# Self-attention scores on quarters of the array in two PSUM banks, and two pieces of TensorE work moved

### Which function is being tuned?

```python
# x: 32 sequences x 64 tokens x 128;  ctx: the same shape
def layer(x, ctx, mask):
    x = x + self_attention(layernorm(x))       # 8 heads of 64, causal
    x = x + cross_attention(layernorm(x), ctx, mask)   # 16 heads of 8, exp(log_C)*tanh(score)
    x = x + experts(layernorm(x))              # 8 experts, top 2, silu(gate) * up
    return x

def self_attention(tokens):                    # wq, wk, wv: (8, 128, 64)
    t = tokens * rsqrt(mean(tokens**2) + eps) * rms_w
    q, k, v = (einsum('bnd,hde->bhne', t, w) for w in (wq, wk, wv))
    score = einsum('bhie,bhje->bhij', q, k) * 64 ** -0.5
    attn = softmax(where(causal_mask, -max, score))
    out = einsum('bhij,bhje->bhie', attn, v) * sigmoid(t @ w_gates)
    return einsum('bhne,hed->bnd', out, wo)
```

### Which lines change?

The keys are kept as they come from the projection, without zeros, in one ScalarE copy; the VectorE copy and the GpSimd zeroing go. The scores of each head, pair and sequence become a product of their own over 64 rows, on a quarter of the array. The two heads of a pair, and so the row halves, write to different banks: the former fourth `quad` bank and `sw`. The mask is added by four products. The maximum and the shift read both banks. In the TensorE list of a step the cross scores move behind the output projection, and the values' projection moves ahead of the weighed cross values. Two waits are new: the scores for an old tile's tanh, and the cross scores for the shift of tile i.

```diff
-        kbd = several("kbd", [P, NJ, 2, 2, S])
+        k_sb = several("k_sb", [P, NJ, P])
...
+        five = stack.enter_context(nc.psum_tensor("five", [P, 5, 512], F32))
+        quad = five[:, 0:4]
+        sw_bank = five[:, 4]
...
-        s_ps = sw_bank.rearrange("p (h k) -> p h k", h=H)
+        s_ps = five[:, 3:5, 0:256].rearrange("p a (j k) -> p a j k", j=NJ)
...
             def scores(t):
...
+                after(pe, k_ready, t)
                 after(pe, shifted, t - 1)
                 after(pe, x1_ready, t - 2)
+                after(pe, tanh_ready, t - 3)
                 for j in range(NJ):
+                    for a in range(2):
+                        for b in range(2):
+                            rows, cols = slice(a * 64, a * 64 + 64), slice(b * S, (b + 1) * S)
+                            mm(s_ps[cols, a, j], qT_sb[t % BUFS][rows, j, cols],
+                               k_sb[t % BUFS][rows, j, cols], start=(j == 0), stop=False,
+                               skip_group_check=True)
+                for a in range(2):
                     for b in range(2):
-                        mm(sw_bank[b * S:(b + 1) * S, j * P:(j + 1) * P],
-                           qT_sb[t % BUFS][:, j, b * S:(b + 1) * S],
-                           kbd[t % BUFS][:, j, b].rearrange("p a k -> p (a k)"), start=(j == 0),
-                           stop=False, skip_group_check=True)
-                mm(s_ps, ident_b, causal_b.unsqueeze(1).broadcast_to([P, H, S]), start=False,
-                   skip_group_check=True).then_inc(s_done, 1)
+                        rows, cols = slice(a * 64, a * 64 + 64), slice(b * S, (b + 1) * S)
+                        ins = mm(s_ps[cols, a], ident_b[rows, rows],
+                                 causal_b[rows].unsqueeze(1).broadcast_to([S, NJ, S]),
+                                 start=False, skip_group_check=True)
+                ins.then_inc(s_done, 1)
...
             def cross_scores(t):
...
+                after(pe, shifted, last(t + 2))
...
# TensorE's step
+                if has(i, 1):
+                    project_o(i - 1)
                 if has(i, 2):
                     cross_scores(i - 2)
-                if has(i, 1):
-                    project_o(i - 1)
...
+                if has(i, 0):
+                    project_v(i)
                 if has(i, 2):
                     cross_attend(i - 2)
                 if pair_at(i, 5):
                     rank(i - 5)
-                if has(i, 0):
-                    project_v(i)
...
# ScalarE
             def evacuate_k(t):
-                if t < BUFS:
-                    act.wait_ge(kbd_zeroed, t + 1)
                 after(act, k_done, t)
-                copy(kbd[t % BUFS][64:128, :, :, 1], k_ps[64:128]).then_inc(k1_ready, 1)
+                copy(k_sb[t % BUFS], k_ps).then_inc(k_ready, 1)
...
# VectorE
-            def evacuate(t):
-                if t < BUFS:
-                    dve.wait_ge(kbd_zeroed, t + 1)
-                after(dve, k_done, t)
-                nc.vector.tensor_copy(kbd[t % BUFS][0:64, :, :, 0], k_ps[0:64]).then_inc(k0_ready, 1)
```

More of the change, by code:

```diff
@@ L213, in decoder_layer @@
         slot_i = several("slot_i", [P, 2 * TOPK], I32, n=2)
-        quad = stack.enter_context(nc.psum_tensor("quad", [P, 4, 512], F32))
+        five = stack.enter_context(nc.psum_tensor("five", [P, 5, 512], F32))
+        quad = five[:, 0:4]
         qp_bank, v_bank = quad[:, 0], quad[:, 1]
-        ko_bank, sw_bank, turn_bank, few_bank = [
+        sw_bank = five[:, 4]
+        ko_bank, turn_bank, few_bank = [
             stack.enter_context(nc.psum_tensor(f"{n}_bank", [P, 512], F32))[:, :]
-            for n in ("ko", "sw", "turn", "few")]
+            for n in ("ko", "turn", "few")]
         xs_ps = quad[:, :, 0:HG * S]
         qk_ps = qp_bank.rearrange("p (j t) -> p j t", j=NJ)
-        k_ps = ko_bank.rearrange("p (j b k) -> p j b k", j=NJ, b=2)
+        k_ps = ko_bank.rearrange("p (j t) -> p j t", j=NJ)
         oT_ps = ko_bank.rearrange("p (j t) -> p j t", j=NJ)
         v_ps = v_bank.rearrange("p (b j e) -> p b j e", b=2, j=NJ)
-        s_ps = sw_bank.rearrange("p (h k) -> p h k", h=H)
+        s_ps = five[:, 3:5, 0:256].rearrange("p a (j k) -> p a j k", j=NJ)
         ca_ps = quad[:, 2, 0:HH * 2 * XC].rearrange("p (h b c) -> p h b c", h=HH, b=2)
@@ L240, in decoder_layer @@
         l_ctx, l_ctxT = sem("l_ctx"), sem("l_ctxT")
-        kbd_zeroed, zeroed, bcst_ready, xscale_ready, valid_ready = (
-            sem("kbd_zeroed"), sem("zeroed"), sem("bcst_ready"),
+        zeroed, bcst_ready, xscale_ready, valid_ready = (
+            sem("zeroed"), sem("bcst_ready"),
             sem("xscale_ready"), sem("valid_ready"))
@@ L250, in decoder_layer @@
         q_done, k_done, v_done, gate_done = sem("q_done"), sem("k_done"), sem("v_done"), sem("gate_done")
-        qT_ready, k0_ready, k1_ready, v_ready = (
-            sem("qT_ready"), sem("k0_ready"), sem("k1_ready"), sem("v_ready"))
+        qT_ready, k_ready, v_ready = sem("qT_ready"), sem("k_ready"), sem("v_ready")
         egate_ready, s_done, max_ready, shifted, probs_ready = (
@@ L469, in project_k @@
                 after(pe, tT_ready, t)
-                after(pe, k0_ready, t - 1)
-                after(pe, k1_ready, t - 1)
+                after(pe, k_ready, t - 1)
                 after(pe, oT_ready, t - 2)
@@ L512, in scores @@
                 after(pe, qT_ready, t)
-                after(pe, k0_ready, t)
-                after(pe, k1_ready, t)
+                after(pe, k_ready, t)
                 after(pe, shifted, t - 1)
                 after(pe, x1_ready, t - 2)
+                after(pe, tanh_ready, t - 3)
                 for j in range(NJ):
-                    for b in range(2):
-                        mm(sw_bank[b * S:(b + 1) * S, j * P:(j + 1) * P],
-                           qT_sb[t % BUFS][:, j, b * S:(b + 1) * S],
-                           kbd[t % BUFS][:, j, b].rearrange("p a k -> p (a k)"), start=(j == 0),
-                           stop=False, skip_group_check=True)
-                mm(s_ps, ident_b, causal_b.unsqueeze(1).broadcast_to([P, H, S]), start=False,
-                   skip_group_check=True).then_inc(s_done, 1)
+                    for a in range(2):
[5 more added lines that the diff above has]
+                for a in range(2):
+                    for b in range(2):
+                        rows, cols = slice(a * 64, a * 64 + 64), slice(b * S, (b + 1) * S)
[3 more added lines that the diff above has]
+                ins.then_inc(s_done, 1)
             def turn_p(t):
@@ L542, in attend @@
                 after(pe, v_ready, t)
-                after(pe, k0_ready, last(t + 1))
-                after(pe, k1_ready, last(t + 1))
+                after(pe, k_ready, last(t + 1))
                 if not has(t + 1, 0):
@@ L701, in step @@
                 if i == 0:
-                    keep_warm(2, quad[:, 3])
+                    keep_warm(2, quad[:, 2])
                 if has(i, 0):
@@ L1148, in normalize @@
                                         ALU.subtract, ALU.mult).then_inc(t_ready, 1)
-            def evacuate(t):
-                if t < BUFS:
-                    dve.wait_ge(kbd_zeroed, t + 1)
-                after(dve, k_done, t)
-                nc.vector.tensor_copy(kbd[t % BUFS][0:64, :, :, 0], k_ps[0:64]).then_inc(k0_ready, 1)
             def row_max(t):
                 after(dve, s_done, t)
-                nc.vector.tensor_reduce(rowmax[t % BUFS], s_ps, AX_X, ALU.max).then_inc(max_ready, 1)
+                nc.vector.tensor_reduce(rowmax[t % BUFS].rearrange("p (a j) -> p a j", a=2), s_ps,
+                                        AX_X, ALU.max).then_inc(max_ready, 1)
             def shift(t):
                 after(dve, max_ready, t)
-                nc.vector.tensor_tensor(probs[t % BUFS], s_ps, rowmax[t % BUFS].unsqueeze(2).broadcast_to([P, H, S]),
-                                        ALU.subtract).then_inc(shifted, 1)
+                nc.vector.tensor_tensor(
+                    probs[t % BUFS].rearrange("p (j a) k -> p a j k", a=2), s_ps,
+                    rowmax[t % BUFS].rearrange("p (a j) -> p a j", a=2).unsqueeze(3).broadcast_to(
+                        [P, 2, NJ, S]), ALU.subtract).then_inc(shifted, 1)
             def sum_probs(t):
@@ L1448, in step @@
                     cross_weigh(i - 3)
-                if has(i, 0):
-                    evacuate(i)
                 if has(i, 4):
@@ L1620, in _ @@
             x1_variance(13)
-            evacuate(15)
             cross_invert(12)
@@ L1842, in power @@
                 nc.gpsimd.tensor_tensor(dst, src, half[:, 0:dst.shape[1]], ALU.pow).then_inc(semaphore, 1)
-            for k in range(BUFS):
-                ins = nc.gpsimd.memset(kbd[k].rearrange("p j b a k -> p (j b a k)"), 0.0)
-                ins.then_inc(kbd_zeroed, 1)
             for k in range(2):
```

### What does the profiler show before the change?

One profiled execution on the slowest core, in us unless ns is written; L12 is line 12 of the kernel. 1 busy time (PEld: TensorE's weight loads), 2 busy tenths in 40 slices (PEclk: granted clock), 3 DMA queues, 4 the chain that ended last, 5 costly groups with the idle time before them and its releaser, 6 DMA issues.

```text
span 276.9 us, 8586 instructions
## 1 busy us (share of the span) xinstructions
PE 245.6 (89%) x2818; PEld 182.2 (66%) x2818; DVE 192.8 (70%) x809; ACT 164.5 (59%) x347; POOL 130.6 (47%) x187
## 2 busy tenths in 40 slices
PE   7899999999999999999999977597998999999400
PEld 2777887877878888888788765354565666666300
DVE  2667678889889889888898888646753544444316
ACT  2445776676677577577577555459655477776200
POOL 5042321332455555564464575545565755555600
PEclk9999999999999999999999999559999999999855
DMA  7996999400000000000000000121233223221067
GB/s 237 305 431 245 376 391 394 166 4 2 2 11 23 12 12 23 12 12 22 12 12 22 23 22 13 43 66 51 70 87 89 59 65 79 81 75 39 16 203 252
DMA packets 18617, 28.10 MB, mean 102 GB/s; under 512 B 3070, under 2 KB 13057, under 8 KB 18192
## 3 DMA queue, kind: packets, MB, share of 16 engines
q1 hardware_dynamic: 15008, 21.85, 23.8%
q0 software_dynamic: 2272, 4.27, 4.6%
q10 hardware_dynamic: 1296, 1.45, 1.5%
HBM read 13.13 MB, written 14.89 MB: 101 GB/s over the span
## 4 chain that ended last, share of the span: by engine, by line
PE 80%; DVE 6%; issue 5%; DMA 4%; ACT 2%; POOL 1%; ACTq 0%; DVEq 0%; POOLq 0%
PE quad L452 33%; PE sw_bank L452 18%; PE ko_bank L452 11%; PE few_bank L452 6%; PE quad L535 3%; PE quad L783 3%; DMA y_all<-results 2%; PE ko_bank L763 2%; PE turn_bank L463 1%; DVE res_all L1835 1%; DMA x_all<-in_x 1%; POOL results L1943 1%; PE turn_bank L635 1%; PE few_bank L573 1%; DMA results<-y_sb,meta 1%
## 5 line engine op out<-in xcount | busy, mean ns | idle before, releaser
L1842 POOL TENSOR_TENSOR rstd<-var,cst 128x1 f32<-128x1 f32 (+1 forms) x32 | 25.3, 790 | 81.0 <-DVE var L1244 56.1
L1943 POOL DMA_INDIRECT results<-y_sb,meta x39 | 37.9, 971 | 27.5 <-DVE y_sb L1604 13.6
L1902 POOL DMA_INDIRECT slots<-pay,slot_i x32 | 33.4, 1044 | 11.8 <-issue 6.5
L452 PE MATMUL quad<-guT_sb,gT_sb 128*128 x52 | 27.6, 612 | 0.2 <-issue 0.2
L452 PE MATMUL quad<-downT_sb,hT_sb 128*128 x156 | 24.5, 280 | 1.8 <-DVE y_sb L1604 1.3
L452 PEld LDWEIGHTS quad<-downT_sb,hT_sb 128*128 128x128 f32 x156 | 20.8, 191 | 6.1 <-issue 6.0
L1034 ACT ACTIVATE gT_sb<-ko_bank,small_sb 128x128 f32<-128x128 f32 x39 | 17.8, 457 | 7.8 <-PE ko_bank L763 7.2
L1588 DVE TENSOR_TENSOR hid<-jsilu,quad 128x256 f32<-128x256 f32 x26 | 10.9, 420 | 16.5 <-ACT jsilu L1023 16.4
L783 PEld LDWEIGHTS quad<-cst,hid 128*128 128x128 f32 x78 | 10.4, 141 | 17.6 <-issue 10.8
L966 ACT ACTIVATE etanh<-quad,xscale 128x1024 f32<-128x1024 f32 x16 | 17.8, 1113 | 5.0 <-PE quad L452 3.5
L918 ACT ACTIVATE v_sb<-quad 128x512 f32<-128x512 f32 x16 | 9.6, 597 | 17.3 <-PE quad L452 17.3
(11 more groups left out here) (156 smaller groups left out, 628.0 us busy)
## 6 DMA issues: line engine op xcount, KB each, us to landing
slots<-empty_sb SPq DMA_DIRECT2D x16, 528.0 KB, 6.8
g_sb<-slots SPq DMA_DIRECT2D x39, 66.0 KB, 1.9
guT_sb<-in_guT SPq DMA_DIRECT2D x1, 2048.0 KB, 12.6
ctxT_all<-in_ctxT SPq DMA_DIRECT2D x1, 1024.0 KB, 9.3
downT_sb<-in_downT SPq DMA_DIRECT2D x1, 1024.0 KB, 14.7
y_all<-results SPq DMA_DIRECT2D x3, 256.0 KB, 4.8
y_all<-results ACTq DMA_DIRECT2D x3, 256.0 KB, 5.5
out_y<-res_all SPq DMA_DIRECT2D x3, 256.0 KB, 2.9
```

Of the source, the lines that this page charges most:

```text
L452: return pe.matmul(o, lhsT=l, rhs=r, start=start, stop=stop, **kw)
L1842: nc.gpsimd.tensor_tensor(dst, src, half[:, 0:dst.shape[1]], ALU.pow).then_inc(semaphore, 1)
L1902: nc.gpsimd.indirect_dma_start(slots, bass.IndirectOffsetOnAxis(slot_i[k][:, c:c + 1], 0), pay[k][:, c // TOPK, c % TOPK, :], None, bounds ...
L1943: nc.gpsimd.indirect_dma_start(results, bass.IndirectOffsetOnAxis(meta[k][:, 1:2].bitcast(I32), 0), y_sb[k][:, :], None, bounds_check=TOPK ...
```

### How long did it take before?

| | |
|---|---|
| time, median of three | 279.07 us |
| profiled execution, its own time | 278.67 us |
| span in the profile | 276.9 us |
| TensorE products busy (PE) | 245.6 us, 89% |
| TensorE weight loads busy (PEld) | 182.2 us, 66% |
| VectorE (DVE) | 192.8 us, 70% |
| ScalarE (ACT) | 164.5 us, 59% |
| GpSimd (POOL) | 130.6 us, 47% |

### Did it help?

Change in run time: +5.6%.

The changed kernel took 296.77 us (median of ten, 292.59 to 299.94) against 279.27 us for the kernel before (median of ten, 278.45 to 282.91). The ratio is 1.0559, 95% interval 1.0499 to 1.0618: slower. The forecast was 272.6 us, between 268.5 and 277.5. The profiled execution took 296.31 us, with a span of 294.3 us. A few executions with a lower clock are in the medians and left out of the ratio.

What follows compares the result with a forecast made beforehand. TensorE, busy 59.92 of 60 us from 48 to 108 us, was taken as the bound. From 279.07 us, 8 us saved at scores and mask and 1.5 us given back for the moves made 272.6 us, between 268.5 and 277.5.

Steps and rivals of the forecast that it cites:

- The two moves cost no work; they take away slack; I give back 1.5 us: TensorE's step order: output projection may wait 0.2 to 0.4 us for the shift every second tile; 1.5 us lost in all.
- VectorE has slack: In the stage from 48 to 108 us, VectorE is busy only 53.22 of 60 us.
- The later cross scores push tanh and exp, but the values' projection fills that time: In TensorE's step: moved cross scores delay ScalarE's tanh and exp, but the values' projection covers the delay; no separate size.
- Scores at about 0.6 us, 0.5 us less a tile with the mask: Self scores on array quarters: 1.03 to about 0.6 us; mask 0.39 to about 0.3; 0.5 us less a tile.
- 16 tiles make 8 us: Over the tile steps: the 0.5 us saved a tile at scores and mask, for 16 tiles, gives 8 us.
- The step of 10.4 us that I took for the pace: TensorE's time for a tile, about 10.4 us, read from output projection at 98.07 to the next at 108.52.
- The strongest way to the other side: Scores' 32 loads run one behind the other, saving nothing; waits for shift and exp take 3 us: 282; no own chance.

### Why was the prediction wrong?

**The main cause.** The cross scores were moved behind the output projection, right in front of the key and query projections. Tanh reads the four banks of the cross scores, and the query projection writes the first of them. Before, the output projection and the key projection, 1.9 us of work, lay between the two, and covered tanh, which ends 1.9 us after the cross scores start. After the move only the key projection, 0.9 us, lies between, and TensorE stands 0.54 us in each step: the slot from the key projection's start to the query projection's went from 0.90 to 1.44 us. With both moves made in the old kernel and nothing else changed, it took 299.19 us against 278.73; with only the cross scores put back in the changed kernel, it took 281.19 us, where the changed kernel took 296.77. So the place of the cross scores is worth most of the loss: 15.6 us by the medians, 13 by the ratios to the kernel before (1.0079 against 1.0559). With the values' projection in its old place as well, it is worth 12 by the ratios (1.0005 against 1.044). The stand behind tanh itself is 7.0 us of that, by the trace. The rest comes through the waits and the clock listed next; of these only the wait for the shift was made shorter by a run of its own.

**What else the moves uncovered.** The profile of the changed kernel gives these terms over 13 tile steps, which took 17.0 us more than before:
- the query projection behind tanh: 13 times 0.54, 7.0 us;
- the output projection behind the shift: 0.3 to 1.6 us in six steps, 5.8 us;
- the routing behind the places that VectorE makes from the ranking: 0.50 us more in five steps, 2.5 us; the values' projection had lain between ranking and routing;
- the transposed cross values behind their scaling, 0.2 to 0.4 us in eight steps, 1.8 us;
- slightly longer slots of the output and the query projection, 2.1 us;
- one halt within a group of products near 46 us, 1.9 us;
- two spells at the lower clock, 2.5 us.

That is 23.6 us. Less 13 times 0.41 us saved at the scores, 5.3 us, and 1.1 us of shorter slots of the values' projection, 17.2 us is left, where 17.0 was measured.

**"The two moves cost no work; they take away slack; I give back 1.5 us".** This is the step that failed. I followed one of the waits, the one of the output projection for the shift, and took its slack from one kernel's rows. The wait for tanh stands in the code of the query projection, two calls behind the moved one, and that for the places in the code of the routing; I passed over both. Made in the old kernel with nothing else changed, the two moves cost 20 us, not 1.5.

**"VectorE has slack".** In sum, yes: 53.2 of 60 us busy. But its list is in order, and one instruction in it, the reciprocal of the cross attention's sums, now waits for the weighed cross values, which start 8.2 us after the scores' start where it was 7.0: 12.9 us of waiting from 60 to 168 us, where it never appeared before. All behind it, the shift among it, is late, and the output projection waits up to 1.5 us for the shift. Filling that wait with two ready instructions gave 292.42 us, ratio 1.0434 (1.0361 to 1.0506) where the whole change has 1.0559 (1.0499 to 1.0618): a smaller part than the place of the cross scores.

**"The later cross scores push tanh and exp, but the values' projection fills that time".** It does not fill the time in front of the query projection, where the wait is. It only stands between exp and the weighed cross values, and holds those back by its own 0.9 us. With the values' projection alone put back the kernel took 291.44 us, 5.3 us less by the medians and 3.3 by the ratios (1.044 against 1.0559).

**"Scores at about 0.6 us, 0.5 us less a tile with the mask".** The mechanism was right, with the size a little off. From the scores' start to the mask's it is 0.52 us where it was 1.03. The mask's row shrank from 0.39 to 0.29 us, but what it holds of TensorE, to the start of the next group, stayed at 0.22, and the gates behind it took 0.32 us instead of 0.21. Net 0.41 us, against 0.5 forecast. The 32 loads took 0.56 us where 0.46 was estimated. The Trainium skill, "TensorE: Matmul & The Clock Gate", Part 3, "The mechanism", says that weight loads overlap running products when they lie in another row group, and that tiles run together. The trace agrees: the 32 loads on all four quarters lie within 0.56 us, and the 32 loads of the same size in the attention, which uses two quarters, within 1.01.

**"16 tiles make 8 us".** Most of this gain was not there to be had even without the moves. With the quarters kept and both moves undone the kernel took 279.95 us, ratio 1.0005 (0.9918 to 1.0091), which leaves room for 2.3 us of gain and not for 8. In its trace TensorE reaches the cross scores earlier, but these now share a bank with the self scores and wait for the shift: 3.6 us from 60 to 168 us, up to 0.9 each. In one step VectorE starts the maximum 2.2 us after the scores start, as it did before, since its list has other work in front of it. So the time that the scores gave back was waited for at the shift. That a TensorE busy 59.92 of 60 us had a second engine close behind it, I did not see. (The step of 10.4 us that I took for the pace was the longer of two kinds; over 13 steps it was 10.1.)

**The strongest way to the other side**, 282 us with loads one behind the other, did not happen. Its other half, waits for the shift and for ScalarE, did, and cost far more than the 3 us given to it.

### What carries over to other kernels?

- When a piece of work is moved in an in-order list, write down for every call between its old and its new place, and for the calls behind it, which wait it has and what has just been put in front of its releaser. A bank that is written again soon after its reader was started is the first to look for: here the work between the cross scores and the next writer of their banks shrank from 1.9 to 0.9 us, and tanh needs 1.1.
- An engine at 99.9% hides how close the next one is. Before a saving on it is multiplied by the number of tiles, look at whether the next engine's release comes earlier too; here it did not, and a saving of 0.41 us a step, made without the moves, brought nothing measurable.
- Test the parts of a change alone: the part that was meant to bring the gain was neutral by itself, and a change of order that costs no instruction lost 20 us.

### What did the runs show of the hardware?

**The clock fell after short waits of TensorE, most times.** In the changed kernel TensorE stood 1.52 us before 95.30 us; the granted clock is 0.83 in the two microseconds from 94, 0.50 (1.2 GHz) from 96, and back at 1.00 from 99. In that step the cross scores' slot took 1.08 us where it has 0.62, and the output projection's 1.95 where it has 1.09. A wait as long before 119.75 us did not bring the clock down. With only the values' projection put back there were two waits of 1.52 us, and the clock fell behind both (0.60 from 92 to 94 us, 0.57 from 116 to 118). An earlier spell in the changed kernel (0.50 from 48 to 50 us) followed the halt told below. In the kernel before, the clock was 1.00 from 18 to 168 us, and so it was with the moves alone, where the longest wait for the shift was 1.2 us. So a wait can cost nearly as much again behind it, and not every time.

**VectorE's small instructions grew where they met GpSimd's.** The copy of the top weights and the product of one-hot and place have the same sizes in both kernels. Before (least, median and longest, in ns):
```profile
L1324 DVE COPY pay<-top x5: 149/152/153, 63.3 to 144.9; 128x4 f32<-128x4 f32 x5
...
L1348 DVE TENSOR_TENSOR scratch<-onehot,place x12: 155/157/173, 63.4 to 165.0; 128x16 f32<-128x16 f32 x12
```
After:
```profile
L1327 DVE COPY pay<-top x5: 169/504/505, 68.3 to 159.9; 128x4 f32<-128x4 f32 x5
...
L1351 DVE TENSOR_TENSOR scratch<-onehot,place x10: 171/590/823, 68.5 to 161.1; 128x16 f32<-128x16 f32 x10
```
Being late, four of the five pairs now lie beside GpSimd's work, as here:
```profile
113.96 0.97 POOL L1899 DMA_INDIRECT slots<-pay,slot_i  x1 [0.30 <-issue]
...
114.55 0.50 DVE L1327 COPY pay<-top 128x4 f32<-128x4 f32 x1
...
114.92 0.76 POOL L1887 COPY pay<-xn_sb 128x256 f32<-128x256 f32 x2
114.96 1.33 DVE L1351 TENSOR_TENSOR scratch<-onehot,place 128x16 f32<-128x16 f32 x2
115.62 0.63 POOL L1859 TENSOR_TENSOR vcb<-ctx_all,side_ok 128x256 f32<-128x256 f32 x1
```
The Trainium skill, "SBUF — State Buffer", section "Who interferes with whom", says that a VectorE instruction with two SBUF inputs contends with a GpSimd instruction that reads SBUF, and that one in a two-port mode and GpSimd lock each other out of a shared port pair for a whole instruction. The trace agrees for the products: the two together took 1.33 us beside GpSimd's copies and product in all four pairs, and 0.26 us in the fifth, at 68.48 us, where GpSimd was idle. An indirect issue alone did not stretch them: in the kernel before, two such products from 164.92 us lay within one (164.80 to 165.86) and took 0.26 us. No run here took GpSimd's work away, so the cause is argued from these pairs, not shown by an experiment.

**A halt within a group.** In the kernels with quarters TensorE stopped once between 42 and 49 us in the middle of 32 equal products that wait for nothing; in the changed kernel:
```profile
47.27 1.25 PE L453 MATMUL ko_bank<-pT_sb,v_sb 64*64 64x64 f32 x22 [1.27 <-issue]
```
The slot of that group was 0.4 to 1.9 us longer in all six kernels with quarters than its usual 1.08 us, and had the usual length in the kernel before and in the one with the moves alone. The DMA engines were 0.91 to 0.93 busy from 18 to 48 us in all kernels, and the queue of kind "instruction" carried 27 packets, 0.44 MB, with quarters and 24, 0.39 MB, without. That points to late instructions; nothing was run to show it.
